# Attention and experts on one core: order of the q and k loads, and places of the feed-forward front in the last group

## The edit

The loads of group 0 stay behind the stores of chunk 2, but those of group 1 go from behind chunk 3 to behind all the stores. The eight loads of a group now alternate between the lower and the upper 64 partitions. TensorE waits for group 1 only at the first max unit that reads it (number 20 of 26). In the last group the units of the front move: transposes of xn2 from exp unit 12 to 8, router and second output projection from 17 to 12, and the transpose of the coefficients from behind the group to exp unit 19. The parts of GpSimd and ScalarE move with them (8 key tiles k in a group).

```diff
-        FRONTS = {EXPS // 8: 0, 5 * EXPS // 8: 1, 7 * EXPS // 8: 2}
+        FRONTS = {2: 0, 8: 1, 12: 2, EXPS - 1: 3}
 ...
             def load_group(b, g):
-                for r in range(PAIR):
-                    heads, tokens, base = slice(g * HG + r, (g + 1) * HG, PAIR), bass.ds(b * S, S), r * ROWS
-                    for p in range(PARTS):
+                tokens = bass.ds(b * S, S)
+                for p in range(PARTS):
+                    for r in range(PAIR):
+                        heads, base = slice(g * HG + r, (g + 1) * HG, PAIR), r * ROWS
                         sp.dma_start(q_ext[base + p:base + KS:PARTS, g, :, :].bitcast(F32), ...
+                    for r in range(PAIR):
+                        heads, base = slice(g * HG + r, (g + 1) * HG, PAIR), r * ROWS
                         sp.dma_start(k_ext[base + p * PARTS * DK:base + (p + 1) * PARTS * DK, g, :, :].bitcast(F32), ...
 ...
             for c in range(CPB, NC):
                 store_parts(c, c % 2)
-                if c - CPB < 2:
-                    load_group(0, c - CPB)
-            for g in range(2, G):
+                if c == CPB:
+                    load_group(0, 0)
+            for g in range(1, G):
                 load_group(0, g)
 ... GpSimd, attention(b, last), for each g and k
+                        if last and g == G - 2 and k == ST - 1:
+                            normalise_o(0, 0, 1)
                         if last and g == G - 1:
-                            if k == 0:
-                                normalise_o(0, 0, 1)
-                            elif k == 3:
+                            if k == 1:
                                 invert_std(0)
                                 normalise_o(1, 1, 1)
+                            elif k == 6:
+                                split_coef(0)
 ...
-            split_coef(0)
 ... ScalarE, attention
                         if last and g == G - 1:
-                            if k == 5:
+                            if k == 3:
                                 copy_xn2_t(0, 0)
-                            elif k == 7:
+                            elif k == 4:
                                 exp_logits(0)
 ... TensorE, before the first max units
             pe.wait_ge(qk_loaded[0], LOADS * 16)
-            pe.wait_ge(qk_loaded[1], LOADS * 16)
             for number, u in enumerate(LEAD_UNITS):
+                if number == LEAD_N - len(EARLY_UNITS):
+                    pe.wait_ge(qk_loaded[1], LOADS * 16)
 ... TensorE, front(at); coef_turn(c) itself is only moved ahead of it
                 elif at == 2:
                     route(0, 0)
                     o_project(1)
+                elif at == 3:
+                    coef_turn(0)
 ...
-            coef_turn(0)
```

More of the change, by code:

```diff
@@ L868, in route, with coef_turn @@
                 mm.then_inc(logits_ready, 1)
+            def coef_turn(c):
+                pe.wait_ge(coef_ready, c + 1)
+                pe.wait_ge(xn2_t_ready, c + 1)
+                for t in range(TPC):
+                    mm = nc.tensor.transpose(coef_bank()[:, t * P:(t + 1) * P],
+                                             coef_parts[:, t, :, :].rearrange("p e r -> p (e r)"), identb[:])
+                mm.then_inc(coef_turned, 1)
             def front(at):
@@ L927, in _ @@
                 value_piece(NG - 1, G - 1, *which)
[L930 to L937, removed]
             def coef_widen(c, j):
```

## The computation

```python
x = L0_attn_X                                  # 4 x 1024 x 128
x = x + attn(layernorm(x), q_proj, k_proj, v_proj, o_proj)   # causal softmax, 16 heads of 8
x = x + ffn(layernorm(x), ...)
# attn: scores = q k^T / sqrt(8), causal mask, softmax, times v, heads joined by o_proj
# ffn: shared = down(silu(x gate) * (x up)); router softmax over 8 experts, the 2 highest kept as coef;
#      routed = sum over experts of coef * down_e(silu(x gate_e) * (x up_e)); routed + shared
```

## The kernel as it stood

| what | before |
|---|---|
| median of 3 runs | 674.36 us (673.98 to 676.43) |
| the profiled execution | 676.2 us, span 674.5 us |
| TensorE busy | 609.6 us, 90% |
| VectorE busy | 505.8 us, 75% |
| ScalarE busy | 383.6 us, 57% |
| GpSimd busy | 173.4 us, 26% |
| first max unit starts | at 55.35 us |
| first gate matmul starts | at 538.80 us |

### Profiler output for the unedited kernel

The page is one execution under the profiler, slowest core; times in us unless marked ns, Lnnn a source line. Parts: engine busy times, 40 slices in busy tenths (PEclk is TensorE's granted clock), DMA queues, the critical chain, the costliest instruction groups (busy, mean ns, idle before and its releaser), DMA issues.

```text
span 674.5 us, 13552 instructions
## 1 busy us (share of the span) xinstructions
PE 609.6 (90%) x4436; PEld 309.2 (46%) x4436; DVE 505.8 (75%) x768; ACT 383.6 (57%) x469; POOL 173.4 (26%) x344
## 2 busy tenths in 40 slices
PE   4846889999999799999989999799987799999997
PEld 2523434444444244444434444344433366666664
DVE  6947968888888578888868888688862277777774
ACT  2511046777776467777657776567776544444441
POOL 4387112231222113213212132122224211111110
PEclk9975559999999699999989999899999999999999
DMA  8799200440421204133040340400051003111001
GB/s 199 235 223 260 35 1 7 71 74 8 73 57 23 68 10 74 26 51 76 7 73 23 54 76 6 84 4 11 11 164 41 9 5 110 47 47 47 16 17 32
DMA packets 32516, 41.32 MB, mean 61 GB/s; under 512 B 6352, under 2 KB 21584, under 8 KB 32400
## 3 DMA queue, kind: packets, MB, share of 16 engines
q1 hardware_dynamic: 32464, 40.59, 26.5%
HBM read 25.10 MB, written 15.47 MB: 60 GB/s over the span
## 4 chain that ended last, share of the span: by engine, by line
PE 74%; DVE 10%; issue 5%; ACT 4%; DMA 4%; POOL 1%; SPq 1%; DVEq 0%; POOLq 0%; ACTq 0%
PE ps L773 30%; PE ps L812 21%; DVE max_parts L1074 7%; PE ps L952 5%; PE ps L954 5%; PE ps L964 5%; PE ps L796 4%; ACT probs_long L682 3%; DMA k_parts<-qk_split 3%; PE ps L850 1%; PE ps L946 1%; PE ps L866 1%; DVE qk_split L1033 1%; PE ps L859 1%; PE ps L781 1%
## 5 line engine op out<-in xcount | busy, mean ns | idle before, releaser
L1074 DVE TENSOR_REDUCE max_parts<-ps 128x2 f32<-128x1024 f32 (+4 forms) x320 | 350.7, 1116 | 76.0 <-PE ps L773 61.6
L682 ACT ACTIVATE probs_long<-ps 128x1024 f32<-128x1024 f32 (+2 forms) x288 | 269.1, 953 | 160.1 <-PE ps L773 158.9
L773 PE MATMUL ps<-k_ext,q_ext 62*128 62x128 f32 (+3 forms) x1152 | 156.6, 345 | 23.5 <-DVE qk_split L1033 7.1
L773 PE MATMUL ps<-q_ext,k_ext 64*128 64x512 f32 (+3 forms) x768 | 152.1, 423 | 11.8 <-DVE max_parts L1074 7.8
L584 POOL TENSOR_SCALAR_AFFINE_SELECT probs_long<-probs_long 128x256 f32<-128x256 f32 x192 | 76.7, 406 | 330.2 <-ACT probs_long L682 330.1
L812 PE MATMUL ps<-probs_long,v_ext 128*32 128x512 f32 (+3 forms) x1280 | 151.9, 547 | 0.0
L773 PEld LDWEIGHTS ps<-k_ext,q_ext 62*128 62x128 f32 x1152 | 101.1, 201 | 89.3 <-ACT probs_long L682 31.9
L773 PEld LDWEIGHTS ps<-q_ext,k_ext 64*128 64x128 f32 x768 | 69.1, 190 | 141.2 <-DVE max_parts L1074 78.5
L707 ACT ACTIVATE silu<-ps 128x512 f32<-128x512 f32 x40 | 23.9, 597 | 53.9 <-PE ps L954 53.8
L964 PEld LDWEIGHTS ps<-down_w,act 128*128 128x128 f32 x320 | 40.4, 192 | 8.5 <-issue 7.7
L964 PE MATMUL ps<-down_w,act 128*128 128x128 f32 x320 | 42.7, 276 | 0.1
(11 more groups left out here) (92 smaller groups left out, 406.7 us busy)
## 6 DMA issues: line engine op xcount, KB each, us to landing
q_ext<-q_parts SPq DMA_DIRECT2D x64, 128.0 KB, 4.1
k_ext<-k_parts SPq DMA_DIRECT2D x64, 128.0 KB, 4.3
q_parts<-qk_split SPq DMA_DIRECT2D x8, 512.0 KB, 2.8
k_parts<-qk_split SPq DMA_DIRECT2D x8, 512.0 KB, 3.9
x_all<-L_attn_X SPq DMA_DIRECT2D x8, 256.0 KB, 4.2
o_dram<-o_sb SPq DMA_DIRECT2D x64, 32.0 KB
o_in<-o_dram SPq DMA_DIRECT2D x8, 256.0 KB, 3.1
linv_in<-linv_dram SPq DMA_DIRECT2D x8, 256.0 KB, 3.7
```

Source lines behind the costliest of these rows:

```text
L682: nc.scalar.activation(heads.rearrange("p (s r) n -> p r s n", r=PAIR), slot_banks(slot, len(pairs) * (hi - lo)) .rearrange("p r (s n) -> ...
L773: mm = nc.tensor.matmul(ps[:, to:to + hi - lo], left_of[rows, g, s, left_at * P:(left_at + 1) * P], right_of[rows, g, s, lo:hi], start=sta ...
L1074: return nc.vector.tensor_reduce(to, scores, axis=AX.X, op=ALU.max)
```

## Measured

The edit saved 0.91% of the run time.

| | before | after |
|---|---|---|
| median (12 runs each) | 675.3 us (672.54 to 678.15) | 669.17 us (663.76 to 672.93) |
| ratio, 95% interval | | 0.9909 (0.9883 to 0.9935) |
| profiled execution, its span | 676.2 us, 674.5 us | 670.3 us, 668.6 us |

The change makes the kernel 6.1 us faster (4.4 to 7.9 us by the interval), where 10 us was forecast; 669.17 us lies above the range of 659.5 to 668.5 us.

The account below looks back on a forecast made before the run. Most of the kernel was taken as bound by TensorE, with gains at two places where it waits: 5.2 + 2.6 + 1.7 - 0.5 = 9.0 us, plus about 1 us of clock, so 674.4 - 10 = 664.4 us, range 659.5 to 668.5 us.

Parts of the forecast that it names:

- Stores no longer behind group 1's loads: End of the projections: chunk 4's stores go out some 5.5 us earlier, max units start near 50.1 us, 5.2 us earlier.
- The bound named: End of the projections: TensorE's own last projection, ending at 48.1 us, then limits, followed by ScalarE's copy and VectorE's two splits.
- The alternation of the loads: Group loads: alternating partitions bring nothing more that the path sees.
- Transposes of xn2 at unit 8: Last group: with earlier inversion on GpSimd, xn2 is there when unit 8 comes, within half a microsecond; 2.6 us gained.
- costs the group about what it cost at 17: Last group: the router at unit 12 costs about the same as at unit 17; no separate term in the sum.
- Coefficients' transpose inside the group: Last group's end: the first gate matmul then waits only for the last copy of o; 1.7 us gained.
- The clock: TensorE's clock falls less often with shorter idle stretches; about 1 us gained.
- Late masks: GpSimd's masks come up to a microsecond later at two places, taking back about 0.5 us.

Follow-up runs that it names:

- the loads' half: Only group 1's loads behind all stores, alternating partitions and late wait, last group as before, against the kernel before: 671.2 us against 674.11 us, ratio 0.9964.
- the last group's: Only the last group's front moved to exp units 2, 8, 12 and 19, loads as before, against the kernel before: 670.55 us against 674.11 us, ratio 0.9948.
- the projection apart: Whole change with coefficients left behind the group, plus second output projection moved to exp unit 14; against the kernel before: 669.55 us against 675.73 us, ratio 0.9897.

## Review

### Why the prediction was right in its direction and too large by 4 us

The forecast was 664.4 us, 10 us faster; the kernel became 6.1 us faster (675.3 to 669.17 us, ratio 0.9909, 0.9883 to 0.9935). **The gain comes first from the stores that no longer stand behind a megabyte of loads (TensorE's first max unit 4.1 us earlier by the profiles, 3.2 us by the pair of kernels with one half each), and second, in the profiles, from a feed-forward stage that starts at full clock (1.7 us). The main cause of the shortfall is that the last attention group itself became only 0.2 us shorter (31.36 to 31.16 us from its first exp to the first gate matmul), where the forecast had 3.8 us: what the earlier transposes of xn2 gained ahead of exp unit 18 was spent again on the router's block at exp unit 12, and the coefficients' transpose inside the group cost 1.0 us.** Each half of the change alone was faster than before: the loads' half by 2.4 us (ratio 0.9964), the last group's by 3.5 us (ratio 0.9948, 0.9918 to 0.9979).

The group's stretch in four profiles, each row with one block moved against the row above, and all but the first with the new order of the loads (us; from the first exp to exp unit 18, and from there to the first gate matmul):

| kernel | to unit 18 | behind it | sum |
|---|---|---|---|
| before | 25.48 | 5.88 | 31.36 |
| transposes at unit 8, router at 17, coefficients behind | 22.79 | 6.01 | 28.80 |
| router and projection at unit 12 as well | 25.14 | 4.42 | 29.56 |
| coefficients' transpose inside as well (the change) | 25.76 | 5.40 | 31.16 |

The time between the first exp and exp unit 2 varies by 0.6 us among these profiles, ahead of the blocks that were moved to units 8 and 12.

- **Stores no longer behind group 1's loads: right in mechanism, too large in size.** The forecast let the first max unit start 5.2 us earlier. From GpSimd's first memset of q_ext it came after 22.03 us before and 17.91 us after, 4.1 us less; in the two kernels with one half of the change each it was 20.77 and 17.54 us, 3.2 us less. The bound named was the right one: TensorE's last projection, not a DMA, now releases ScalarE. The term was mis-sized by TensorE's clock. Its projections of the last but one chunk ran at half speed for longer, 3.62 us against 3.09 us for q and k and 1.67 us against 1.05 us for v, so that the last projection ended 15.9 us behind GpSimd's first memset against 14.8 us: 1.1 us. From that end to the first max unit it took 2.02 us, where the forecast had 2.0 us. The loads' half alone made the whole kernel 2.4 us faster (ratio 0.9964, 0.9941 to 0.9986). The alternation of the loads between lower and upper partitions showed no gain, as forecast: without it the ratio was 0.9964 too.
- **Transposes of xn2 at unit 8: right, 2.6 us forecast, 2.6 to 3.0 us shown.** With the transposes moved and the router left at unit 17 (and the coefficients behind the group) the stretch was 28.80 us against 31.36 us. From exp unit 2 to unit 18, where three profiles with the old front agree within 0.01 us (22.61 to 22.62 us), it was 19.63 us.
- **The router "costs the group about what it cost at 17": this step failed.** At unit 12 it holds ScalarE for 4.04 us, at unit 17 for 2.22 us (2.55 us before). With the router at 12 and the coefficients behind the group it took 25.14 us from the first exp to unit 18, and with the router at 17 it took 22.79 us: 2.35 us more. From exp unit 2 to unit 18 it was 22.56 us against 19.63 us, 2.9 us more, all that the transposes had brought. Behind unit 18 the early router gave 1.6 us back (4.42 us against 6.01 us), so that its place cost the whole stretch 0.8 us. Two things make it up. At unit 12 ScalarE's copy of xn2 stands right ahead of the router, so TensorE waits 0.67 us, does 1.06 us of router matmuls, waits 0.60 us for the logits and only then does the projection. And TensorE's clock fell in that block: the projection took 2.05 us, where at unit 17 it took 1.13 us, and the scores behind it 1.22 us. With the router at 17 the granted clock over that stretch was 1.00, with it at 12 it was 0.86 (0.84 in the kernel after). In the kernel after the granted clock was 1.00 up to 518.50 us and 0.50 from there: it fell at the end of the router's matmuls (517.39 to 518.45 us), behind the 0.67 us wait for the copy and before the 0.60 us wait for the logits was over. With the projection moved to unit 14, and that wait with it, it fell at the router all the same (1.00 up to 520.50 us, then 0.50). At unit 17 it did not fall, neither with the 0.60 us wait alone nor in the kernel before, which had 0.43 us ahead of the router and 0.60 us behind it. The Trainium skill says, in "TensorE: Matmul & The Clock Gate", section "Part 1: The HAM clock gate", that the clock goes between half and full by how busy TensorE has been recently; the rows agree with that. How much of the block's price is the waits and how much the clock was not separated. Moving the projection alone to unit 14 took 1.5 us off the group (29.56 to 28.08 us).
- **Coefficients' transpose inside the group, 1.7 us forecast: this step failed too.** From unit 18 to the first gate matmul it was 5.88 us before and 5.40 us after, 0.5 us less. Left behind the group, but with the logits' exponential early as in the change, it was 4.42 us, so the place inside costs 1.0 us. VectorE had the coefficients by 526.40 us (a start of 526.09 us and 0.31 us), but GpSimd splits them in program order behind the masks of key tile 5, which end at 529.41 us; the transpose starts at 530.70 us, the scores of the last exp unit stand behind it, ScalarE waits 1.33 us, and the masks of key tile 6 come late as well. What the change saved of the wait behind the group comes from the router's early place, with the logits' exponential (6.01 to 4.42 us in the table above).
- **The clock, 1 us forecast: right in sign; in the profiles the slow stretch is moved rather than gone.** The feed-forward stage took 135.7 us before and 134.0 us after, since its first matmuls ran at full speed (granted clock 1.00 against 0.59). In all three profiles with that gain the slow clock sat in the router's block instead (0.84 to 0.86 there); in the two kernels that relieved this block the slow start was back (0.61 and 0.58, 135.6 and 135.7 us). That the one brings about the other is not shown: the kernels with the projection at unit 12 and at unit 14 took the same 4.4 us from unit 18 to the first gate matmul, at a granted clock of 1.00, and one began the stage at 1.00 and the other at 0.58. From the first exp of the last group to the end it was 167.1 us before, 165.2 us after, 163.5 us with the coefficients behind, 164.4 us with the router at 17 as well, and 163.8 us with the projection apart.
- **Late masks, 0.5 us back: not told apart.** In the kernel after TensorE waits 0.47 us for the masks of the last key tile; what masks cost elsewhere lies inside the waits above.

The sum by what was measured: 3.2 to 4.1 us at the stores, 0.2 to 0.5 us in the last group, 1.7 us at the start of the feed-forward stage, which is 5.1 to 6.3 us against the 10 us forecast.

What stays open: the half on the loads starts the max units 3.2 to 4.1 us earlier and yet moved the whole time by 2.4 us. The interval (0.9 to 4.0 us) all but covers it, and the unchanged middle of attention (first exp to the last group) took from 417.2 to 422.1 us in the profiles, so single profiles cannot say whether part of it is given back there. The whole times do not tell apart the kernels that differ in the place of one block of the last group (ratios 0.9858 to 0.9909, with intervals that overlap); where that gain went is shown by one profile of each. Why TensorE stayed slow for longer in the last projections of all six kernels with the new place of the loads was not tried: the wait ahead of them is 6.44 or 6.45 us in all eight.

### What to carry to other kernels

A wait that a moved block removes has to be checked against the waits at the block's new place: the router's block at exp unit 12 cost as much as the wait that had gone from there, and only two kernels that differ in this block's place (router at 17: 22.79 us, at 12: 25.14 us) showed where the gain went. Splitting a chain of short matmuls with waits between them took 1.5 us off this group in one profile, though the whole time showed no gain by it. An in-order engine that prepares data for another (GpSimd behind its masks here) counts from where it stands in its own program and not from when its input is ready. Loads that nobody needs soon belong behind stores that somebody waits for; here that was 3.2 to 4.1 us at the next stage's start for one megabyte, and 2.4 us (0.9 to 4.0) of the whole time.

### What the runs showed of the hardware that was not expected

VectorE's normalisation of one chunk takes 1.1 us, and 7.2 us where GpSimd's memsets of 32x4096 run beside it. The timeline of the kernel after:

```profile
31.00 1.11 DVE L1033 TENSOR_SCALAR xn<-x_all,mv,rstd 128x128 f32<-128x128 f32 x4
...
34.57 3.50 POOL L533 MEMSET q_ext<- 32x4096 f32 x1
34.62 7.20 DVE L1033 TENSOR_SCALAR xn<-x_all,mv,rstd 128x128 f32<-128x128 f32 x4
...
38.13 3.54 POOL L533 MEMSET k_ext<- 32x4096 f32 x1
```

The four tensor_scalar instructions begin with the first memset and end with the second (41.82 against 41.67 us). In the trace two of them end at 38.15 and 38.22 us, just behind the first memset (38.07 us), and two at 41.75 and 41.82 us, just behind the second. VectorE's splits, one of whose inputs is in PSUM, start at 41.74 us beside the third memset and take 1.27 us for two, as they do without a memset beside them (1.28 us). Every profile of the study shows the 7.19 or 7.20 us, and TensorE then waits 6.44 us for xn ahead of chunk 7's transposes: it holds the projections in both kernels, and is why chunk 3's stores, which the alternation made land sooner, were not what anybody waited for. The Trainium skill states in "SBUF — State Buffer", section "SBUF: two separate sides", that a pair of ports is shared by GpSimd and those VectorE instructions that use both pairs of ports, as an exclusive lock held for a whole instruction; the two engines' rows fit that. No kernel with the memsets elsewhere was run.

TensorE's clock made a difference of 1.7 us from the first gate matmul to the end for the same instructions (135.6 to 135.7 us against 133.9 or 134.0 us), and in the eight profiles whether it was slow there went with the group ahead. The three kernels with router and projection together at unit 12 had a granted clock of 0.84 to 0.86 up to unit 18 and 1.00 behind; the kernels of before, of the loads alone (with and without alternation), with the router at 17 and with the projection apart had 0.90 to 1.00 up to unit 18 and then 0.54 to 0.61 at the start of the feed-forward stage. So the slow time lay in one place or in the other, and a whole time alone would not have shown it.

The granted clock also differs between runs of one kernel. The 12 runs of the kernel after go from 663.76 us at a mean granted clock of 0.953 to 672.93 us at 0.936, a spread of 9 us, which is more than the change gains; a single run of each kernel would not have been enough to see that gain.
